# Even pacing of the attention blocks, a lag of six behind the row maxima, and ten ScalarE blocks a group

## The edit

A step now stands up to six behind the maxima rather than four. The clipping at zero is taken over the whole count and no longer within a group, so that the last steps of a group go on at two a chunk over the border, where before four stood at the first chunk of a turn and none at the second. In groups of eight tiles ScalarE forms ten blocks by itself rather than nine, in groups of four 14 rather than 15, at other places, and the parts of the finish move by up to two steps.

```diff
-    LAG = 4
+    LAG = 6
...
-    ON_ACT = {8: tuple(range(5, 54, 6)), 4: tuple(range(5, 64, 4))}
+    ON_ACT = {8: (7, 13, 19, 23, 29, 35, 39, 45, 51, 55), 4: tuple(range(7, 60, 4))}
...
-            return 0 if g == 0 else NJ * (g - 1) + max(0, (q + 1 - first_chunk[g]) * NJ // (NC * SIZES[g]) - LAG)
+            return 0 if g == 0 else max(0, NJ * (g - 1) + (q + 1 - first_chunk[g]) * NJ // (NC * SIZES[g]) - LAG)
...
-            PLACES = {4: 0, 8: 1, 12: 2, 16: 3, 20: 4, 28: 5, 36: 6, 40: 7, 44: 8, 48: 9, 52: 10}
+            PLACES = {6: 0, 10: 1, 14: 2, 18: 3, 22: 4, 26: 5, 38: 6, 42: 7, 46: 8, 50: 9, 54: 10}
```

## The program it belongs to

```python
h = maximum(layernorm(x), 0)                      # x: 8192 x 64
s1 = (h @ W) @ a[:64]; s2 = (ent @ W) @ a[64:]    # ent: 8192 x 64
scores = s1[:, None] + s2[None, :]                # 8192 x 8192
e = where(scores > 0, scores, 0.2 * scores)
e = where(adj > 0, e, NEG_BIG)                    # adj: int32, 256 MiB
att = softmax(e, axis=1)
out = x + elu(att @ ent + h)
```

## Baseline

| what | before |
|---|---|
| median of 3 runs (lowest, highest) | 1315.18 us (1314.21, 1318.05) |
| profiled execution | 1317.39 us, span 1315.6 us |
| VectorE (DVE) busy | 1210.1 us, 92% |
| TensorE (PE) busy | 1105.0 us, 84% |
| ScalarE (ACT) busy | 1080.5 us, 82% |
| GpSimd (POOL) busy | 347.9 us, 26% |

### One profiled run, no edit

How to read it: one execution, slowest core, us unless ns; L and a number is a source line. 1 busy time by engine, 2 the same in 40 slices (tenths; PEclk the granted TensorE clock), 3 DMA queues, 4 the chain that set the end, 5 groups by cost and what they waited for, 6 DMA issues and landing times.

```text
span 1315.6 us, 21620 instructions
## 1 busy us (share of the span) xinstructions
PE 1105.0 (84%) x8683; PEld 455.4 (35%) x8683; DVE 1210.1 (92%) x1162; ACT 1080.5 (82%) x1108; POOL 347.9 (26%) x244
## 2 busy tenths in 40 slices
PE   2517777999899997999899997989899998888897
PEld 1512222433334332433334332433333333333342
DVE  6899998999999999999999999999999998999674
ACT  5858897888888988888888988888888988787575
POOL 0011111112011211222021211222011213889587
PEclk9757888999999999999999999999999999999899
DMA  9589886766566665666576665766566664330000
GB/s 255 224 320 347 306 309 227 254 224 238 206 241 224 242 249 196 239 234 227 215 255 225 234 248 208 248 231 228 206 243 237 223 249 154 129 129 12 5 2 16
DMA packets 55028, 278.24 MB, mean 211 GB/s; under 512 B 21136, under 2 KB 21136, under 8 KB 22160
## 3 DMA queue, kind: packets, MB, share of 16 engines
q1 hardware_dynamic: 53616, 272.66, 58.5%
q0 software_dynamic: 1312, 4.20, 1.0%
HBM read 274.74 MB, written 2.10 MB: 210 GB/s over the span
## 4 chain that ended last, share of the span: by engine, by line
PE 36%; DVE 26%; ACT 19%; issue 16%; POOL 1%; DMA 1%; DVEq 0%; SPq 0%; ACTq 0%; POOLq 0%
PE acc L927 17%; DVE dump L719 14%; DVE weights L765 10%; ACT weights L504 8%; PE masked_ps L908 8%; PE dens L962 7%; ACT codes L490 6%; ACT shifts L548 1%; ACT weights L500 1%; PE aux L980 1%; PE dens L943 1%; PE masked_ps L891 1%; PE aux L875 1%; ACT codes L458 1%; DMA adj_buf<-in_adj 1%
## 5 line engine op out<-in xcount | busy, mean ns | idle before, releaser
L765 DVE SCALAR_TENSOR_TENSOR weights<-u_rows,v_cols,masked_ps 128x1024 f32<-128x1024 f32 (+1 forms) x507 | 569.9, 1156 | 66.0 <-PE masked_ps L908 58.8
L719 DVE CUSTOM_DVE_ANT_0 dump<-s_rows,codes 128x2048 uint8<-128x2048 bf16 x256 | 618.7, 2417 | 8.8 <-ACT codes L490 5.0
L504 ACT ACTIVATE weights<-weights,s_cols 128x1024 f32<-128x1024 f32 (+1 forms) x507 | 519.2, 1048 | 119.2 <-DVE weights L765 114.6
L927 PE MATMUL acc<-weights,ent 128*64 128x512 f32 x2048 | 516.6, 621 | 62.8 <-ACT weights L504 61.5
L490 ACT ACTIVATE codes<-adj_buf 128x2048 fp8e4<-128x2048 int32 x200 | 378.3, 1897 | 10.2 <-DMA adj_buf<-in_adj 10.1
L908 PE MATMUL masked_ps<-shifts,codes 128*128 128x128 bf16 x4096 | 297.3, 222 | 86.8 <-DVE weights L765 26.9
L908 PEld LDWEIGHTS masked_ps<-shifts,codes 128*128 128x128 fp8e4 x4096 | 236.3, 99 | 356.1 <-DVE weights L765 153.7
L962 PE MATMUL dens<-weights,ones 128*32 128x512 f32 x1664 | 224.2, 611 | 0.0
L346 POOL TENSOR_SCALAR codes<-adj_buf 128x2048 uint8<-128x2048 int32 x56 | 107.9, 1927 | 397.0 <-DVE chunk_max L719 208.5
L927 PEld LDWEIGHTS acc<-weights,ent 128*64 128x64 f32 x2048 | 123.4, 138 | 255.2 <-issue 146.7
L361 POOL TENSOR_TENSOR codes<-weights 128x1024 f32<-128x1024 f32 (+1 forms) x64 | 140.9, 2213 | 69.7 <-ACT weights L504 69.4
(11 more groups left out here) (105 smaller groups left out, 345.8 us busy)
## 6 DMA issues: line engine op xcount, KB each, us to landing
adj_buf<-in_adj SPq DMA_DIRECT2D x256, 1024.0 KB, 4.8
ent<-in_L_gnn_entity_embs SPq DMA_DIRECT2D x4, 512.0 KB, 6.8
codes<-in_x SPq DMA_DIRECT2D x4, 512.0 KB, 9.5
x_tile<-in_x POOLq DMA_DIRECT2D x7, 256.0 KB, 5.2
out<-h_tile POOLq DMA_DIRECT2D x7, 256.0 KB, 4.8
x_tile<-in_x POOLq DMA_DIRECT2D x2, 128.0 KB, 5.0
out<-h_tile POOLq DMA_DIRECT2D x2, 128.0 KB, 4.2
a_sb<-in_L_gnn_a SPq DMA_DIRECT2D x2, 0.2 KB, 2.3
```

Source lines behind the costliest of these rows:

```text
L504: nc.scalar.activation(weights[:, n, cols], weights[:, n, cols], ACT.Exp, bias=s2_cols[:, j:j + 1]).then_inc(weights_ready, 1)
L719: dve.tensor_tensor_reduce(out=dump[:, :], in0=s2_rows[:, c * CH:(c + 1) * CH], in1=codes[:, code_slot(g, c), k, :].bitcast(U8), scale=1.0 ...
L765: dve.scalar_tensor_tensor(out=weights[:, n, cols], in0=u_rows[:, g % 2, 0:w], scalar=v_cols[:, j:j + 1], in1=mask_slot(s), op0=ALU.max, o ...
L927: last = pe.matmul(acc[odd * F:(odd + 1) * F, w], ent[:, j + odd, 0:F], weights[:, n, cols.start + w.start:cols.start + w.stop], start=(j ...
```

## Expected

The prediction took VectorE, busy 140.3 us of a 148 us turn, to set the pace. It summed 1315.2 - 7.4 + 0.7 - 4.2 + 1.5 = 1306 us, with a range of 1296 to 1316 us.

## On the chip

The edit hardly moved the run time (-0.38%).

The kernel after the change takes 1309.82 us (median of 6 runs, 1308.62 to 1310.94) against 1315.36 us for the kernel before beside it. The ratio is 0.9962, with a 95% interval of 0.9951 to 0.9972: faster by about 5.5 us. The profiled spans differ by 7.0 us (1315.6 and 1308.6).

What follows compares the result with a forecast made beforehand.

Steps and rivals of the forecast that it cites:

- The tenth block: In six turns with ten blocks on ScalarE, one block less on VectorE saves 6 x 1.24 = 7.4 us.
- The border is worth little: At the turn of a group, the even spread removes about 2 us of TensorE idle time, alone worth little.
- Mask waits fall by a tenth: VectorE's 7.2 us of mask waits a turn fall by 0.7 us, 4.2 us over six turns.
- The forecast's 2.4 us for a maximum: In a turn of eight tiles, each of VectorE's 32 maxima takes about 2.4 us.
- The first, narrow turn: The first group's turn, with 14 ScalarE blocks rather than 15, gives back about 0.7 us.
- The end: Two more blocks left behind the last maxima add 1.5 us.
- The way to a slower time: Three ScalarE blocks four steps apart make masks late: 10 us of waits a turn, about 1327 us; slower 0.11.

## Afterwards

### Why the direction was right and most of the sum was not

The main cause of the shorter time is the even border of the groups together with the lag of six. The five middle turns of groups of eight tiles took 742.9 us before and 733.9 us after. With the new pacing (even border, lag of six, moved finish) and ScalarE's old lists they took 733.0 us. With the even border alone, at a lag of four, they took 749.1 us and the kernel 1322.1 us; with the lag of six, the new lists and the old bunched border they took 741.8 us and the kernel 1318.7 us. Neither half pays without the other. The clock, which fell for a few microseconds in some turns and not in others, does not explain it: without such a drop a turn took 147.6 us before, 145.3 us with the new pacing and 148.3 us with the lag of six and the bunched border; with one it took 149.2 us before, 146.7 us after and 149.5 us with the even border alone.

The new pacing was not enough for a shorter kernel. With both old lists of ScalarE's blocks it took 1317.0 us, slower than before, since the first, narrow turn and a stretch near the end grew; the new narrow list has to stand beside it.

**The tenth block: 7.4 us of the forecast, nothing measured.** The forecast took VectorE, busy 95% of a turn, as the pace and counted each block taken from it as 1.24 us. With one of the ten blocks given back to VectorE the kernel took 1309.9 us, as with ten (1309.8 us); in the turns compared VectorE worked 1.2 us longer and waited 1.2 us less for masks. Being busy for 95% of a turn is not the same as setting its length. In a middle turn of the kernel after, the chain of work that ended last runs through TensorE (features 28.5%, denominators 14.3%, masks 10.1%) and ScalarE, and none of it is VectorE's. Where six blocks stood together, pairs started 3.86 us apart although VectorE needs 2.47 us for one: TensorE's own work for a pair filled the 3.86 us.

**"The border is worth little": wrong, and it is the cause.** The forecast named TensorE's wait of about 2 us at the border and put it at nothing, because VectorE had almost no gap there (0.16 us in the row read). But VectorE was not the engine to judge by. The wait itself is not the whole account either: waits of TensorE for the new group's diagonals fell from 25.8 to 13.0 us with the change, and to 13.5 us with the even border alone, which gained nothing. What both edits together do shows as the shorter turn (147.6 and 145.3 us at the same clock) and as fewer waits for masks within these two turns (5.6 and 4.2 us).

**Mask waits fall by a tenth: wrong sign.** Over the program they rose from 58.8 to 69.3 us. VectorE's work became shorter, and what feeds it did not become shorter by as much.

**Faster maxima, which the forecast had not seen.** In the wide turns a maximum takes 2.28 us alone and up to 3.01 us when GpSimd forms a code beside it. Mean over all 256: 2417 ns before, 2372 ns after, 11.6 us in all, 9.0 us of them in the middle turns. (The forecast's 2.4 us for a maximum was this mean over the program; with it, 32 maxima and 55 blocks make 145 us, more than the 140.3 us that VectorE was busy.) In the wide turns that too was worth nothing that could be told: two such blocks of the kernel before moved off the codes gave 1312.8 us against 1314.1 us (ratio 0.9992, 0.9982 to 1.0002), and three of the new kernel's moved onto them gave 1310.6 us against 1309.8 us.

**The first, narrow turn: forecast as 0.7 us lost, in truth 3.5 us kept.** There VectorE is busy 106.8 of 109.0 us, does not wait for masks and is the chain that ends last, so slowed maxima cost in full. With the old narrow list under the new pacing six maxima took 3.78 us instead of 3.12 us, the turn 112.3 us and the kernel 1313.4 us. The new list only keeps the turn at the 108.8 us of before, so it prevents a loss of the new pacing.

**The end: forecast as 1.5 us, measured as 5.4 us.** The last two stretches took 136.0 and 92.7 us before, 138.6 and 95.5 us after. All kernels of these experiments with a lag of six have 234 to 239 us there in sum, the two with a lag of four 227 us. The lag moves two wide blocks behind the last maxima; what it gives in exchange stands in the second turn, which began with two more narrow blocks and went from 144.8 to 140.8 us.

**The way to a slower time.** It was put down to ScalarE's blocks standing four steps apart. Three such gaps (ten blocks) or two (nine blocks) made no difference; what did make the kernel slower than before was half of the pacing without the other half, or the new pacing with both of ScalarE's old lists.

The forecast of 1306 us with a range of 1296 to 1316 us held 1309.8 us, but by luck, with errors that cancelled: 7.4 us and 4.2 us that did not come from where they were expected, against about 9 us in the middle turns and 4.0 us in the second turn that were left out, and an end that cost 3.9 us more.

What stays open: why the stretch behind the last wide turn took 143.8 us at a granted clock of 0.94 with the old wide list and either narrow list, about 141 us at 0.96 in three of the other kernels, and 138.6 us at 0.99 in the kernel after. These are single executions. The runs with the old wide list and the new narrow one fell into two clusters, 1304 to 1309 us and 1311 to 1315 us, and the 143.8 us is from the slower, so a part of these differences may be between executions and not between kernels.

Why a lag of four spoils the even border is open too. TensorE's two waits of about 2.2 us at the border stand in the kernels on either side. The moved finish, which that kernel lacked as well, was not tested alone. Against it speaks that no wait of TensorE or VectorE in either trace ended on the finish, and that VectorE was busy only 0.4 us a turn longer without it (141.4 and 141.0 us), while the turn was 2.5 us longer.

### What to carry to other kernels

Before counting a block taken from the busiest engine at its full duration, look whether that engine is on the chain that ends last in that stretch. Here it waited for masks 6 to 8 us a turn, the saved time turned into waiting, and the order of work at the border decided; in the narrow turn, where it waited for none, slower maxima cost in full. Two schedule edits may pay only together, so test each alone and both. A list of places belongs to one pacing: after moving the pacing, place the list anew in every stage, above all where the engine has no slack.

### What the runs showed of the hardware

TensorE's short drops of clock have a price that can be read from turns that are otherwise alike. In the kernel before, a turn took 147.6 us at a granted clock of 1.00 and 149.2 us at 0.99, and TensorE's busy time differed by the same 1.6 us (134.15 and 135.76). The kernel after has such a drop in every middle turn. Two stretches of one such turn, at the drop and behind it:

```profile
658.50:662.10 3.60, 3.59 (x12) 0.77 (x16) 3.12 (x3) 3.60 (x4) 0.00 (x0) 0.53 0.20 43
662.10:666.00 3.90, 3.90 (x38) 1.57 (x40) 2.29 (x2) 3.49 (x3) 0.00 (x0) 1.00 0.74 269
```

The matmuls at the start of the drop, in the timeline:

```profile
658.51 3.61 PE L927 MATMUL acc<-weights,ent 128*64 128x512 f32 x8 [2.22 <-ACT weights L504]
```

Here TensorE had idled for 2.22 us, the granted clock was 0.53 over the next 3.6 us (its lower level is 1.2 GHz, the upper 2.4 GHz), and eight matmuls took 3.61 us instead of 1.94 us. The page TensorE: Matmul & The Clock Gate of the Trainium skill, section "Part 1: The HAM clock gate", says that the clock follows how busy the array has been of late; the trace agrees in that the drop came behind an idle gap. But a gap of this length is not enough. The kernel before has the same wait, at the same place of the turn, once with a drop behind it and once without:

```profile
513.77 2.48 PE L927 MATMUL acc<-weights,ent 128*64 128x512 f32 x8 [2.22 <-ACT weights L504]
...
662.96 1.94 PE L927 MATMUL acc<-weights,ent 128*64 128x512 f32 x8 [2.22 <-ACT weights L504]
```

Which of two such turns loses its 1.6 us is not settled by anything these traces show.

Of VectorE's two large groups only the maxima are slowed by GpSimd: from 2.28 to 3.01 us beside a code in the wide turns, to 3.78 us in the narrow turn with the old list. The blocks of line 765 stay at 1268 to 1283 ns in the middle turns. The maximum reads two inputs from SBUF (the s2 row and the codes), a block reads one from SBUF and its masks from PSUM. That fits the Trainium skill, page SBUF — State Buffer, section "SBUF: two separate sides": a VectorE operation with two SBUF inputs and a GpSimd operation that reads SBUF take the shared pair of ports in turn, each for its whole length. No run here varied the inputs of either operation, so the cause is the page's and only the durations are this case's.
